# Routed rows weighted at eviction and added in memory in three tables; output projection placed ahead of the value product; gathers spread between the first powers

### What is the reference?

```python
p = softmax(scores); attn = einsum("bnqk,bknd->bqnd", p, v)
hid = hidden_states + attn @ o_w.T
x2 = rmsnorm(hid, ln2_w).reshape(-1, h)
probs = softmax(x2 @ gate_w.T)
top_w, top_i = top_k(probs, 4); top_w = top_w / sum(top_w)
wfull = sum(one_hot(top_i, 16) * top_w[..., None], axis=1)
gu = einsum("th,eih->tei", x2, w1); g, u = gu[..., :176], gu[..., 176:]
down = einsum("tei,ehi->teh", silu(g) * u, w2)
routed = einsum("te,teh->th", wfull, down)
return hid + routed + shared_expert(x2)          # times tanh(gate), added to x
```

### What does the change do?

Three parts. First, the weight of a row travels with it in `xtab` (16 weights and 16 copies of the token number beside the 256 values), is picked by VectorE when the block is loaded, and is the scale of the copy from PSUM. GpSimd's scatter now adds in memory: `ytab` is three tables of 1,152 rows, zeroed earlier in the kernel, block r adds to table r mod 3, and its scatter waits until block r-3 has landed. The tail reads three tables and adds them with VectorE alone, several tiles in one instruction; outputs leave two tiles at a time. Second, the output projection stands ahead of the value product in TensorE's order. Third, the eight gathers after the first block are issued two by two between the first powers of GpSimd, where six stood before the second power.

```diff
-XROW = D + E1
-YROWS = B * S * TOPK
+XROW = D + 2 * E1
+CHAINS = 3
+YROWS = B * S + P
...
@@ sync
-            for n in range(PADS):
+            for n in range(PADS - 1):
...
+                if t == 3:
+                    n = PADS - 1
+                    sp.dma_start(xtab[P * PAD * n:P * PAD * n + P * PAD, :].rearrange("(a p) n -> p a n", p=P),
+                                 padrow[:, None, :].broadcast_to([P, PAD, XROW])).then_inc(ld["pad"], 16)
+                    for n in range(CHAINS):
+                        sp.dma_start(ytab[YROWS * n:YROWS * n + YROWS, :].rearrange("(a p) n -> p a n", p=P),
+                                     padrow[:, None, 0:D].broadcast_to([P, YROWS // P, D])).then_inc(ld["pad"], 16)
...
+            for part, (c, lo, hi) in enumerate(YPARTS):
+
+                sp.wait_ge(y_rows[c], added(BLOCKS - CHAINS + YORDER.index(c)))
+                rows = ytab[YROWS * c + P * lo:YROWS * c + P * hi, :].rearrange("(t p) n -> p t n", p=P)
+                sp.dma_start(yin(c, lo, hi), rows).then_inc(ld_y[part], 16)
@@ gpsimd
-                    for t in range(4):
+                    for t in range(2):
                         a_rows(t)
...
-                if k == JOB["B", 0]:
-                    a_rows(4)
-                    a_rows(5)
-                if k == JOB["B", 1]:
-                    a_rows(6)
-                    a_rows(7)
+                for t in range(3):
+                    if k == JOB["B", t]:
+                        a_rows(2 * t + 2)
+                        a_rows(2 * t + 3)
...
                 pool.wait_ge(e_yr, r + 1)
+                if r >= CHAINS:
+                    pool.wait_ge(y_rows[r % CHAINS], added(r - CHAINS))
                 nc.gpsimd.indirect_dma_start(
                     ytab, bass.IndirectOffsetOnAxis(ap=dstI[:, r:r + 1], axis=0), yb[:, r % XB, :],
-                    None).then_inc(y_rows[r % XB], 16)
...
+                    None, compute_op=ALU.add).then_inc(y_rows[r % CHAINS], 16)
@@ vector
-                step(V.tensor_tensor(eq[:, :, :, :], vv[:, :, None, :].broadcast_to([P, TB, TOPK, E1]),
-                                     m8[:, :, 0:TOPK, None].broadcast_to([P, TB, TOPK, E1]), ALU.is_equal))
...
-            def e_chosen(b):
...
-                step(V.tensor_tensor_reduce(out=junk[:, :], in0=xg[:, r % XB, D:XROW], in1=hot[:, r, :], scale=1.0,
-                                            scalar=0.0, op0=ALU.mult, op1=ALU.add, accum_out=dstf[:, r:r + 1]))
...
+                run(V.tensor_tensor_reduce(out=junk[:, :], in0=xg[:, r % XB, D:D + E1], in1=hot[:, r, :], scale=1.0,
+                                           scalar=0.0, op0=ALU.mult, op1=ALU.add, accum_out=wrow[:, r:r + 1]))
+                run(V.tensor_scalar(dstI[:, r:r + 1], xg[:, r % XB, D + E1:D + E1 + 1], spare[:, 0:1],
+                                    float(BIG + YROWS * (r % CHAINS)), ALU.min, ALU.add))
...
-                ins = V.scalar_tensor_tensor(xs[:, t, :], yin(part, t), ws[:, t, k:k + 1], xs[:, t, :], ALU.mult, ALU.add)
...
+                ins = V.tensor_tensor(xs[:, lo:hi, :], xs[:, lo:hi, :], yin(YPARTS[part][0], lo, hi), ALU.add)
...
+                if n == UNITS_N:
+                    combine(0, 0, HEAD)
+                if n == UNITS_N + 1:
+                    combine(1, 0, HEAD)
+            for part in range(CHAINS - 1):
+                combine(part, HEAD, T)
+            for t in range(0, T, 2):
+                combine(CHAINS - 1 + 2 * t // T, t, t + 2)
@@ scalar
                 A.activation(yb[:, r % XB, :], bank[6 + SUM["R", r] % 2][:, 0:D], ACT.Copy,
-                             scale=YSCALE).then_inc(e_yr, 1)
+                             scale=wrow[:, r:r + 1]).then_inc(e_yr, 1)
@@ tensor
+                if 5 <= i < G + 5:
+                    d_project(i - 5)
                 if 3 <= i <= G + 2:
                     d_pv(i - 3)
-                if 5 <= i < G + 5:
-                    d_project(i - 5)
```

More of the change, by code:

```diff
@@ L137, in flamingo @@
         xg = arm[:, 0:XB * XROW].rearrange("p (r n) -> p r n", r=XB)
-        yb = arm[:, 1088:1088 + XB * D].rearrange("p (r n) -> p r n", r=XB)
+        yb = arm[:, XB * XROW:XB * XROW + XB * D].rearrange("p (r n) -> p r n", r=XB)
         xgT = arm[:, 41984:43008].bitcast(fp16).rearrange("p (r l n) -> p r l n", r=XB, l=2)
@@ L274, in flamingo @@
         kb, kbs = sb("kb", [P, T, E1], bf16), sb("kbs", [P, B, E1], bf16)
-        wts, m8 = sb("wts", [P, 2, E1]), sb("m8", [P, 2, 8])
+        m8 = sb("m8", [P, 2, 8])
         vv = sb("vv", [P, 2, E1])
-        eq = front[:, 2304:2432].rearrange("p (u k e) -> p u k e", u=2, k=TOPK)
         rowsI = sb("rowsI", [P, T, TOPK], i32)
-        ws = sb("ws", [P, T, TOPK])
-        iota16, eob, tok4, jcol = sb("iota16", [P, E1]), sb("eob", [P, E1], bf16), sb("tok4", [P, T]), sb("jcol", [P, 1])
-        eqk, krow = front[:, 2432:2560].rearrange("p (u k e) -> p u k e", u=2, k=TOPK), sb("krow", [P, 2, E1])
+        iota16, eob, tokn, jcol = sb("iota16", [P, E1]), sb("eob", [P, E1], bf16), sb("tokn", [P, T]), sb("jcol", [P, 1])
         tables = [arm[:, 11776 + 48 * k:11776 + 48 * k + 48] for k in range(5)]
-        ejf, dstf, ejI, rbI, dstI = tables[0], tables[1], *(w.bitcast(i32) for w in tables[2:])
-        pcol, spare, tgy = sb("pcol", [P, 8]), sb("spare", [P, XB]), sb("tgy", [P, 1])
+        ejf, wrow, ejI, rbI, dstI = tables[0], tables[1], *(w.bitcast(i32) for w in tables[2:])
+        pcol, spare, tgy = sb("pcol", [P, 8]), sb("spare", [P, 1]), sb("tgy", [P, 1])
         junk = sb("junk", [P, E1])
@@ L287, in flamingo @@
         xtab = nc.dram_tensor("xtab", (E1 * RANKS + P, XROW), f32, kind="Internal").ap()
-        ytab = nc.dram_tensor("ytab", (YROWS + XB * P, D), f32, kind="Internal").ap()
+        ytab = nc.dram_tensor("ytab", (CHAINS * YROWS, D), f32, kind="Internal").ap()
         wqo = hid[:, 0:4, :].rearrange("p (k c) n -> p k c n", k=2)
@@ L396, in flamingo, with added @@
         SUM = {key: n for n, key in enumerate(SUMS)}
-        PSUM, VSUM = (0, 1, 2), range(3, T)
-        POOL_SUMS = [(part, t) for part in range(TOPK) for t in PSUM]
+        def added(r):
+            return A_ROWS[r % CHAINS] + 16 * (r // CHAINS + 1)
         ACT_SIDE = {key: 1 + n for n, key in enumerate(
             [key for b in range(B - 1) for key in [(kind, TB * b + u) for kind in ("hi", "hs") for u in range(TB)]
-             + [("exp", b)]] + [("exp", B - 1)] + [(kind, T - TB + u) for kind in ("hi", "hs") for u in range(TB)]
-            + [("ys", *key) for key in POOL_SUMS])}
+             + [("exp", b)]] + [("exp", B - 1)] + [(kind, T - TB + u) for kind in ("hi", "hs") for u in range(TB)])}
         POOL_SIDE = {key: 1 + n for n, key in enumerate(
-            [(kind, TB * b + u) for b in range(B) for kind in ("lo", "xs") for u in range(TB)]
-            + [("sum", *key) for key in POOL_SUMS])}
+            [(kind, TB * b + u) for b in range(B) for kind in ("lo", "xs") for u in range(TB)])}
         XT2 = {key[:2]: 1 + n for n, key in enumerate([key for key in VO_ORDER if key[0] == "T"])}
@@ L418, in flamingo, with yin @@
         S_ORDER = {key: n for n, key in enumerate(key for key in SUMS if key[0] == "S")}
[L420 to L425, removed]
+        YIN_AT = (3840, 8352, 39936)
+        YORDER = [r % CHAINS for r in range(BLOCKS - CHAINS, BLOCKS)]
+        YPARTS = [(c, 0, T) for c in YORDER[:-1]] + [(YORDER[-1], 0, T // 2), (YORDER[-1], T // 2, T)]
+        def yin(c, lo, hi):
+            return arm[:, YIN_AT[c] + D * lo:YIN_AT[c] + D * hi].rearrange("p (t n) -> p t n", n=D)
         MISC = {}
@@ L566, in _ @@
                 sp.dma_start(xg[:, r % XB, :], xtab[bass.ds(at, P), :]).then_inc(ld_x[r % XB], 16)
[L568 to L576, removed]
-                sp.wait_ge(e_out, n + 1)
[L578 to L582, removed]
+            for part, (c, lo, hi) in enumerate(YPARTS):
+                sp.wait_ge(y_rows[c], added(BLOCKS - CHAINS + YORDER.index(c)))
+                rows = ytab[YROWS * c + P * lo:YROWS * c + P * hi, :].rearrange("(t p) n -> p t n", p=P)
+                sp.dma_start(yin(c, lo, hi), rows).then_inc(ld_y[part], 16)
+            for n in range(T // 2):
+                sp.wait_ge(e_out, n + 1)
+                sp.dma_start(out[:, 2 * n:2 * n + 2, :], xs[:, 2 * n:2 * n + 2, :]).then_inc(st_out, 16)
+            sp.wait_ge(st_out, 16 * (NA + T // 2))
         @block.gpsimd
@@ L594, in _ @@
             nc.gpsimd.memset(padrow, 0.0).then_inc(pool_made, 1)
-            nc.gpsimd.iota(spare[:, :], [[P, XB]], base=YROWS - BIG, channel_multiplier=1,
+            nc.gpsimd.iota(spare[:, :], [[0, 1]], base=B * S - BIG, channel_multiplier=1,
                            allow_small_or_imprecise_dtypes=True).then_inc(pool_made, 1)
@@ L605, in _ @@
             pool.wait_ge(pool_made, 9)
-            nc.gpsimd.iota(tok4[:, :], [[TOPK * P, T]], base=-BIG, channel_multiplier=TOPK,
```

(49 more changed lines are left out.)

### What did one profiled run look like?

How to read it: one execution, slowest core, us unless ns; L and a number is a source line. 1 busy time by engine, 2 the same in 40 slices (tenths; PEclk the granted TensorE clock), 3 DMA queues, 4 the chain that set the end, 5 groups by cost and what they waited for, 6 DMA issues and landing times. The chain is left out here.

```text
span 753.8 us, 15771 instructions
## 1 busy us (share of the span) xinstructions
PE 627.2 (83%) x4745; PEld 489.9 (65%) x4745; DVE 611.9 (81%) x2206; ACT 458.9 (61%) x1131; POOL 170.7 (23%) x214
## 2 busy tenths in 40 slices
PE   3878345898999956599999999999998789999990
PEld 2555213677788843478778778877886556677760
DVE  6669578999998785958888889797877589988867
ACT  1842134899999953646656566655576238766542
POOL 4423321000001011000011041103024242444445
PEclk9979756899999987989999999999999899999995
DMA  9611179910210053000111131113110333344454
GB/s 327 237 44 37 56 251 350 350 48 8 87 42 9 1 224 112 28 2 1 29 43 30 29 102 40 33 32 100 55 29 31 107 111 90 116 132 131 131 180 164
DMA packets 50158, 74.03 MB, mean 98 GB/s; under 512 B 5212, under 2 KB 42044, under 8 KB 48924
## 3 DMA queue, kind: packets, MB, share of 16 engines
q1 hardware_dynamic: 43644, 59.09, 24.8%
q0 software_dynamic: 4560, 12.72, 4.8%
q10 hardware_dynamic: 1872, 1.21, 0.5%
HBM read 39.44 MB, written 33.56 MB: 97 GB/s over the span
## 5 line engine op out<-in xcount | busy, mean ns | idle before, releaser
L670 POOL TENSOR_TENSOR rstd<-powin,nhalf 128x1 f32<-128x1 f32 x51 | 35.4, 700 | 314.4 <-DVE powin L734 245.6
L2141 PE MATMUL bank<-arm 128*128 128x256 f16 x768 | 95.5, 275 | 3.4 <-DVE arm L1161 3.4
L2141 PEld LDWEIGHTS bank<-arm 128*128 128x128 f16 x768 | 75.7, 99 | 19.8 <-issue 4.4
L1501 ACT COPY arm<-bank 128x512 f32<-128x512 f32 (+5 forms) x135 | 72.5, 567 | 14.8 <-PE bank L1905 10.4
L1773 ACT ACTIVATE armW<-bank 128x512 f16<-128x512 f32 x64 | 38.0, 594 | 65.0 <-PE bank L2141 64.9
L2367 PE MATMUL bank<-arm 128*128 (+1 forms) x378 | 66.8, 313 | 1.2 <-issue 0.4
L2045 PE MATMUL bank<-arm 128*68 128x128 f32 x512 | 61.2, 273 | 0.0
L700 POOL DMA_INDIRECT ytab<-arm x47 | 45.2, 962 | 63.3 <-ACT arm L1825 63.3
L2045 PEld LDWEIGHTS bank<-arm 128*68 128x68 f32 x512 | 57.9, 141 | 2.5
L1591 ACT ACTIVATE arm<-arm,nmC 128x256 f32<-128x256 f32 x128 | 57.3, 508 | 3.2 <-DVE nmC L1005 3.2
L2301 PE MATMUL bank<-arm 128*128 128x256 f16 x384 | 54.7, 282 | 3.0 <-issue 3.0
(11 more groups left out here) (294 smaller groups left out, 1587.2 us busy)
## 6 DMA issues: line engine op xcount, KB each, us to landing
xtab<-hid SPq DMA_DIRECT2D x3, 5848.0 KB, 36.3
arm<-in_w_moe SPq DMA_DIRECT2D x25, 256.0 KB, 2.6
arm<-xtab SPq DMA_DIRECT2D x47, 136.0 KB, 2.1
arm<-ytab SPq DMA_DIRECT2D x3, 1024.0 KB, 6.8
arm<-in_kwT SPq DMA_DIRECT2D x1, 2048.0 KB, 8.3
arm<-in_qwT SPq DMA_DIRECT2D x1, 2048.0 KB, 8.6
arm<-in_vwT SPq DMA_DIRECT2D x1, 2048.0 KB, 7.9
arm<-in_owT SPq DMA_DIRECT2D x1, 1536.0 KB, 6.8
```

Source lines behind the costliest of these rows:

```text
L1501: A.copy(dst, src).then_inc(s, 1)
L2141: last = M(bank[g % 2][:, S * k:S * k + S], split_piece(kind, q)[:, w_, 512 * i + HD * at:512 * i + HD * at + HD], xT2[:, x_, i, S * b:S * ...
```

### What were the times without the change?

| | before |
|---|---|
| median of three runs | 756.93 us |
| the profiled execution, its own time | 755.61 us |
| its span | 753.8 us |
| TensorE busy | 627.2 us (83%) |
| VectorE busy | 611.9 us (81%) |
| ScalarE busy | 458.9 us (61%) |
| GpSimd busy | 170.7 us (23%) |
| scatters to `ytab`, first and last start | 630.6 and 729.8 us |
| last addition of VectorE ends | 749.4 us |

### Did it help?

Faster: a run takes 1.6% less time than it did.

| | before | after |
|---|---|---|
| median | 757.43 us (4 runs) | 745.00 us (4 runs, 744.08 to 746.52) |
| ratio | | 0.984, 95% interval 0.9822 to 0.9859 |
| span of the profiled execution | 753.8 us | 743.1 us |

The kernel is 12.4 us faster. Both spans can be cut at the same instructions (starts of first and last products and of copies, read from the traces): "head 0" is the start of ScalarE's copy of the value product of head 0 of the attention loop, "head 63" that of the last one.

What follows compares the result with a forecast made beforehand. TensorE was taken to set the pace in the attention loop. From 757 us, less 5 (loop), 2 (front) and 6 (tail), the sum was 744; the forecast said 744.5 us, range 737 to 756.

Steps and rivals of the forecast that it cites:

- the order: Attention loop: the projection fills TensorE's wait before the value product; part comes back elsewhere, 5 us counted as gain.
- the gathers: Front: with two gathers ahead instead of four, the first power runs nearly 2 us earlier; 2 us counted.
- the tail: Tail: wide additions on VectorE without GpSimd beside it, 1 MB less read; VectorE ends near 743.5 us, 6 us gained.
- the removed VectorE steps: VectorE's removed ranking steps: worth perhaps 1 us, which larger rows and later weights take back.
- the wait of 11.1 us: TensorE's stall before the value product in the attention loop, mostly for VectorE's low part of the previous attention tile.
- the last table: Tail: last add starts near 730 us, lands near 735; reading its table takes 5 to 7 us more, then two short additions.
- chains of adding scatters: Scatters wait for the one three before: landing 4 to 5 us fits about 5.5; at 8 us, kernel ends near 769.

### Why was the prediction right, and where a term was off?

The forecast was a gain of 12.5 us from three places (5 in the attention loop by the order, 2 at the front by the gathers, 6 in the tail by the tables), near 744.5 us; 745.0 was measured, 12.4 us faster. The total is right, but it is in part luck: the tail was forecast too large and the removed VectorE steps at nothing, and the two made up for each other. **The main cause is a sum of three parts: the output projection ahead of the value product, 5.0 us by itself; the spread gathers, 2.5 us; and the tables, with the VectorE steps that they make needless, 4.8 us.** The first two are kernels with that change alone (752.58 and 755.04 us against 757.55 before); the last is the difference between the gathers alone (755.04 us) and the full change without its order (750.25 us), so the sum, 12.3 us, checks only one thing: that the order is worth about as much in the finished change, where taking it out costs 5.25 us.

That all three shorten the kernel is shown; the split is known to about 2 us. The medians hold a front that is not steady: the first gather, with none of the three changes ahead of it, starts at 86.8 to 88.3 us in three traces whose programs are the same up to there. Counted from the first copy of a value product to the end, the traces give the order 3.0 and 3.4 us and the tables 7.0 us (444.1 with the gathers alone, 437.1 with the full change without its order), and they give the gathers at most 1 us at that copy.

**The order: forecast 5 us, measured 5.0 and 5.25 by medians, 3.0 and 3.4 in the traces.** The reason given was the wait of 11.1 us before the value product, of which part would come back elsewhere. With the order alone the wait was 4.2 us; with the order taken out of the finished change it was 10.3 us again. Between the copies of the first and the last value product the order gained 2.7 us (280.9 us with the gathers alone, 278.2 with the order alone, neither with a fall of the clock in that stretch) and 2.3 us when it was taken out of the finished change (278.1 against 275.8). So the filled wait is worth somewhat under 3 us, and the forecast of 5 was met by the medians only with what lies outside the loop.

Outside the loop TensorE's clock plays a part. In the last steps of the loop and the first expert products every kernel shows a fall of the granted clock but the finished one and its twin with writing scatters. The kernel before ran at half its clock (granted 0.50, so 1.2 and not 2.4 GHz) from 588 to 594 us: its last 18 projection products took 3.81 us there, and 2.65 at full clock with the gathers alone. The kernels with the gathers alone, with the order alone, with the order taken out and with the VectorE steps put back fell later, among the expert products, to 0.66 as a mean over 5 us, partly at 1.2 and partly at 2.4 GHz: their first three expert units took 9.4 to 9.7 us, 7.7 in the finished kernel. TensorE idled 3.4 to 5.1 us ahead of the expert products where the clock fell, 2.9 us in the two that kept 1.00. That less idle time kept the clock up is what the eight traces agree on; no run changed the idle time alone. The Trainium skill, in "TensorE: Matmul & The Clock Gate", Part 1, says that the gate passes half the pulses after TensorE was idle. The traces agree in direction only: no single idle stretch of TensorE was longer than 1.1 us ahead of the fall in the kernel before, nor longer than 1.7 us ahead of the others.

**The removed VectorE steps: forecast nothing, measured several us.** The forecast valued them at 1 us and let larger rows take that back. This step failed. With the steps put back and nothing else changed, the kernel took 750.44 us against 745.00. Of what its trace lost, 2.6 us lie between the first and the last value product (278.4 against 275.8) and 2.8 us in the expert products: 1.9 in the first three units, with the fallen clock, and 1.1 around the last batch's ranking, which runs there. The steps were priced by their own length on an engine that does not set the pace. But in three heads they stand between the softmax sums and the normalisation for which TensorE's transposes wait: four steps, 1.2 us. They cost 0.7, 0.0 and 1.2 us there. In the last of the three the delay also moved the normalisation beside a GpSimd subtraction of 1.15 us, and it took 1.06 instead of 0.29 us. The Trainium skill, in "SBUF — State Buffer", section "Who interferes with whom", says that VectorE in a two-port mode, which such a scaling can use, and GpSimd block each other; the trace fits that, though it can't show ports. The 5.4 us of the steps and the 5.25 us of the order do not add: either one undone brings the fall of the clock back, and both differences hold it.

**The tail: forecast 6 us, measured 3.1.** This is the second term that was mis-sized. The forecast let VectorE end 7 us after the last product, behind two short additions. It ended 11.0 us after it (13.1 before), and the outputs, four transfers instead of eight, gave another 1.1 us. The forecast looked at the last table alone. That table was in fact late: its last addition, with two reads of 1 MB in flight, landed 7.2 us after its start and not in the 4 to 5 us forecast. But it did not set the end, as VectorE came to it 1.3 us after it was there. What the forecast left out is the table before it: its last addition landed at 725.2 us, its read took 8.1 us beside the others, and behind it VectorE had one wide addition, a late result of the shared expert and six additions, 6.3 us in all. Part of the miss is the price of adding: with the same scatters writing instead, the tail was 1.1 us shorter and the whole kernel 742.42 us.

**The gathers: forecast 2 us, measured 2.5 (1.1 to 3.3).** The first power starts 3.8 us after the first gather instead of 5.7, as forecast, and the last score product of the third block in the finished kernel 2.1 us sooner. In the traces most of this was lost again before the attention loop: in the two main ones 1.6 us, where the granted clock of the first 15 us of the attention products was 0.53 instead of 0.72. The median of the kernel with the gathers alone is the only sign that more than 1 us is kept.

**The risk: chains of adding scatters.** The forecast put a landing at 4 to 5 us against 5.5 for three periods, and named 8 us as the way to a loss. It was 3.7 us until the tables were read, and the scatters kept their pace: first to last start 99.9 us after, 99.1 before. The profile puts 1.7 us of GpSimd's idle time down to landings. What adding does cost is GpSimd's time, 0.6 us an issue.

### What carries over to other kernels?

A short step off the pacing engine is priced by what stands behind it in that engine's order, not by its length: ask which product waits for the next instruction, and what runs on GpSimd by then. When an idle stretch ends a loop, look at the granted clock of the next 10 us as well, since work taken out of the stretch may give back more than itself. In a tail that reads several tables, add up VectorE's work behind each landing, not only behind the last. And when parts of a change are worth a few us each, compare stages that start at the same instruction beside the medians: here the two ways differ by about 2 us for two of three parts.

### What did the hardware show that was not expected?

- An indirect scatter of 128 rows of 1 KB kept GpSimd 0.96 us when it wrote and 1.55 us when it added. Adding landed in 3.7 us from its start, writing (to the one table of the kernel before) in 2.4 us. With two reads of 1 MB in flight the last scatter landed after 7.2 us when it added and 7.0 us when it wrote (the kernel before, second trace), so this delay does not come from adding.

The landings of the 47 writing scatters there:

```profile
DMA to landing us min/median/max: 2.4/2.4/7.0
```

- The row-wise additions of the old tail started 0.88 us apart beside GpSimd's additions and 0.42 us apart behind them: of the 16 that took 10.44 us, eight started before GpSimd was done at 745.74 us and eight after.

```profile
735.56 10.18 POOL L709 TENSOR_TENSOR xs<-xs,arm 128x256 f32<-128x256 f32 x12 [4.83 <-ACT arm L1846]
```

- The timing of the attention loop repeats within 0.1 us for most groups of four heads in traces of the same loop. The two traces of the kernel before differ by 1.6 us ahead of the loop's first value product, and by 0.2 us in all that follows.
